# Ten of the row gathers go from GpSimd to SyncE, and the output's stores from SyncE to ScalarE

**Trace summary.** One profiled execution on the slowest core, in us unless ns is written; L12 is line 12 of the kernel. 1 busy time (PEld: TensorE's weight loads), 2 busy tenths in 40 slices (PEclk: granted clock), 3 DMA queues, 4 the chain that ended last, 5 costly groups with the idle time before them and its releaser, 6 DMA issues.

```text
span 917.5 us, 22733 instructions
## 1 busy us (share of the span) xinstructions
PE 837.2 (91%) x7458; PEld 630.9 (69%) x7458; DVE 680.9 (74%) x2760; ACT 162.6 (18%) x364; POOL 653.4 (71%) x698
## 2 busy tenths in 40 slices
PE   0599999999999999999999999999999999999986
PEld 0366767777777767677677677777677676777776
DVE  6877768778778778677687687787787776877656
ACT  3411111111111111111111111111111121121111
POOL 2577777777777777777777777777777677777770
PEclk9999999999999999999999999999999999999999
DMA  9433333333333333333333333333333333332230
GB/s 269 132 90 89 88 90 90 91 92 90 89 93 90 89 93 87 91 94 88 90 90 90 92 90 88 90 87 86 90 87 86 86 88 90 86 91 79 77 79 24
DMA packets 62131, 84.88 MB, mean 93 GB/s; under 512 B 13217, under 2 KB 50594, under 8 KB 61890
## 3 DMA queue, kind: packets, MB, share of 16 engines
q0 software_dynamic: 32352, 66.30, 27.8%
q1 hardware_dynamic: 15266, 9.99, 3.7%
q10 hardware_dynamic: 14400, 7.08, 2.9%
HBM read 79.32 MB, written 4.00 MB: 91 GB/s over the span
## 4 chain that ended last, share of the span: by engine, by line
PE 80%; DVE 10%; ACT 5%; issue 3%; DMA 1%; ACTq 0%; DVEq 0%; SPq 0%
PE p_gather L1050 45%; PE acc L1034 13%; PE p_even L1063 5%; PE p_even L1107 4%; ACT rows_pe L585 4%; PE p_odd L1107 4%; PE p_count L1041 3%; PE acc L1010 3%; DVE part L842 2%; DVE picks L762 2%; ACT sums L576 1%; DVE hT_m L786 1%; DMA x_sb<-in_x 1%; DVE onehot L753 1%; PE p_even L1085 1%
## 5 line engine op out<-in xcount | busy, mean ns | idle before, releaser
L457 POOL DMA_INDIRECT rows<-h_table,src_T x674 | 641.2, 951 | 222.9 <-issue 189.3
L1050 PE MATMUL p_gather<-h,picks 128*128 128x384 bf16 x2700 | 568.9, 329 | 19.4 <-ACT rows_pe L585 14.6
L762 DVE TENSOR_SCALAR picks<-src_h,pick_id 128x384 bf16<-128x384 f16 x900 | 350.2, 405 | 10.3 <-PE p_gather L1050 10.0
L1050 PEld LDWEIGHTS p_gather<-h,picks 128*128 128x128 bf16 x2700 | 237.6, 102 | 114.6 <-ACT rows_pe L585 21.2
L1034 PE MATMUL acc<-onehot,rows 128*128 128x112 bf16 x2022 | 230.0, 229 | 4.2 <-issue 2.6
L753 DVE TENSOR_SCALAR onehot<-iota_w,rel_T 128x112 bf16<-128x112 bf16 x782 | 204.1, 265 | 1.1 <-DVE rel_T L744 0.7
L1034 PEld LDWEIGHTS acc<-onehot,rows 128*128 128x128 bf16 x2022 | 141.7, 101 | 38.6 <-issue 13.2
L1041 PE MATMUL p_count<-onehot,one_col 128*128 128x112 bf16 x782 | 166.3, 213 | 0.2 <-ACT counts_T L592 0.2
L773 DVE TENSOR_TENSOR sums<-sums,acc 128x112 f32<-128x112 f32 x124 | 33.5, 270 | 165.2 <-ACT sums L576 150.1
L585 ACT ACTIVATE rows_pe<-p_gather 128x384 bf16<-128x384 f32 x108 | 52.9, 490 | 398.0 <-PE p_gather L1050 398.0
L576 ACT ACTIVATE sums<-acc 128x400 f32<-128x400 f32 (+3 forms) x125 | 62.3, 499 | 262.7 <-PE p_count L1041 262.7
(11 more groups left out here) (125 smaller groups left out, 324.4 us busy)
## 6 DMA issues: line engine op xcount, KB each, us to landing
rows<-h_table,src_T POOLq DMA_INDIRECT x674
src_b<-in_src ACTq DMA_DIRECT2D x36, 192.0 KB
nty_row<-in_node_type SPq DMA_DIRECT2D x1, 1562.5 KB
out<-outb SPq DMA_DIRECT2D x24, 64.0 KB, 1.8
h_table<-h SPq DMA_DIRECT2D x2, 672.0 KB
x_sb<-in_x SPq DMA_DIRECT2D x2, 448.0 KB, 6.9
h_table<-h SPq DMA_DIRECT2D x1, 576.0 KB
w_n<-in_L_gnn_W_node SPq DMA_DIRECT2D x1, 512.0 KB
```

The costliest lines, as they stand in the source:

```text
L457: return nc.gpsimd.indirect_dma_start(rows[:, slot].rearrange("p k d -> p (k d)"), None, table, bass.IndirectOffsetOnAxis(ap=idx, axis=0))
L762: nc.vector.tensor_scalar(picks[:, g % 2, j].rearrange("p (q e) -> p q e", q=PICK_GROUP), src_h[:, g % 2, :, 0:P], pick_id[:, j:j + 1], No ...
L1050: last = nc.tensor.matmul(p_rows, lhsT=picks[:, g % 2, j, q * P:(q + 1) * P], rhs=h3[:, j].rearrange("p k d -> p (k d)"), start=j == 0, st ...
```

**Old kernel.**

| what | value |
|---|---|
| time, median of 3 runs | 919.81 us (919.3 to 921.61) |
| profiled execution, its own time | 919.21 us |
| its span | 917.5 us |
| TensorE matmul busy | 837.2 us (91%), 7458 matmuls |
| VectorE busy | 680.9 us (74%) |
| GpSimd busy | 653.4 us (71%) |
| ScalarE busy | 162.6 us (18%) |
| TensorE picking rows (L1050), 2700 matmuls | 568.9 us |
| chain of work that ended last | PE 80%, DVE 10%, ACT 5%, issue 3%, DMA 1% |

**Computes.**

```python
h = jnp.maximum(_layernorm(x, axis=-1), 0.0)
hW = jnp.einsum('nd,tdf->tnf', h, W_edge) + b_edge[:, None, :]
msg = hW[etypes, src]                                   # one row per edge
seg = dst * T + etypes
counts = jax.ops.segment_sum(jnp.ones(msg.shape[0]), seg, num_segments=N * T)
msg = msg / counts[seg][:, None]                        # mean per (node, edge type)
agg = jax.ops.segment_sum(msg, dst, num_segments=N)
hN = jnp.einsum('nd,tdf->tnf', h, W_node) + b_node[:, None, :]
x = x + relu(hN[ntypes, jnp.arange(N)] + agg)
```

**Patch.** Tiles 60, 130, ..., 690 leave GpSimd's list. SyncE loads their source indices into SBUF at the start, reads them eight at a time into registers, and issues one DMA of 768 bytes per row, 128 per tile, into two buffers of a tile each. TensorE waits for those rows by a semaphore of their own. The stores of the output move into ScalarE's program.

```diff
+SP_FIRST = 60
+SP_EVERY = 70
...
+    SP_TILES = list(range(SP_FIRST, NT - 24, SP_EVERY))
...
-    POOL_TILES = [t for t in range(NT) if not by_pe(t)]
+    POOL_TILES = [t for t in range(NT) if not by_pe(t) and t not in SP_TILES]
...
+        rows_sp = sb("rows_sp", [P, 2, 3 * D], BF16)
+        sp_src = sb("sp_src", [len(SP_TILES), P], I32)
...
+            sp.dma_start(sp_src[:], bass.AP(src.tensor, src.offset + SP_FIRST * P, [[SP_EVERY * P, len(SP_TILES)], [1, P]])).then_inc(s_spsrc, 16)
             sp.wait_ge(s_flag, 1)
             unordered = sp.value_load(flag[0:1, 0:1])
             with sp.If(unordered < 1):
-                for b in range(NB):
-                    n = NROW if b == LAST else P
-                    sp.wait_ge(s_final, b + 1)
-                    sp.dma_start(out[b * P:b * P + n], outb[0:n, b % 2]).then_inc(s_stored[b % 2], 16)
-                for k in range(2):
-                    sp.wait_ge(s_stored[k], 16 * ((NB + 1 - k) // 2))
+
+                src_reg = [sp.alloc_register(f"src{u}") for u in range(2 * REG_GROUP)]
+                sp.wait_ge(s_table, 16 * N_TAB)
+                sp.wait_ge(s_spsrc, 16)
+                for i, t in enumerate(SP_TILES):
+                    if i >= 2:
+                        sp.wait_ge(s_tile, SP_TILES[i - 2] + 1)
+                    for e in range(0, P, REG_GROUP):
+                        half = e // REG_GROUP % 2 * REG_GROUP
+                        sp.reg_load(src_reg[half:half + REG_GROUP], sp_src[i:i + 1, e:e + REG_GROUP])
+                        for q in range(REG_GROUP):
+                            row = sp.snap(src_reg[half + q], min_val=0, max_val=N - 1)
+                            sp.dma_start(rows_sp[e + q:e + q + 1, i % 2], table[ds(row, 1), :]).then_inc(s_sprow[i % 2], 16)
...
+            def store(b):
+                n = NROW if b == LAST else P
+                act.wait_ge(s_final, b + 1)
+                act.dma_start(out[b * P:b * P + n], outb[0:n, b % 2]).then_inc(s_stored[b % 2], 16)
...
+                    b, r = divmod(s - 66, STEP)
+                    if r == 0 and 0 <= b < LAST - 1:
+                        store(b)
                     if s == STEP * (LAST - 1) + DONE + 4:
                         base_out(LAST - 1)
                 base_out(LAST)
+                for b in range((NT - 66) // STEP + 1, NB):
+                    store(b)
+                for k in range(2):
+                    act.wait_ge(s_stored[k], 16 * ((NB + 1 - k) // 2))
...
-                if by_pe(t):
+                if t in SP_TILES:
+                    i = SP_TILES.index(t)
+                    pe.wait_ge(s_sprow[i % 2], 16 * P * (i // 2 + 1))
+                    of = rows_sp[:, i % 2].rearrange("p (k d) -> p k d", k=3)
+                elif by_pe(t):
```

More of the change, by code:

```diff
@@ L74, in by_pe @@
         return t % PE_EVERY == 0 and t // PE_EVERY < G_TILES
+    SP_TILES = list(range(SP_FIRST, NT - 24, SP_EVERY))
+    assert not [t for t in SP_TILES if by_pe(t)]
     def pool_tiles_before(t):
-        return t - min(-(-t // PE_EVERY), G_TILES)
-    POOL_TILES = [t for t in range(NT) if not by_pe(t)]
+        return t - min(-(-t // PE_EVERY), G_TILES) - len([s for s in SP_TILES if s < t])
+    POOL_TILES = [t for t in range(NT) if not by_pe(t) and t not in SP_TILES]
     def last_tile_of_bank(k):
@@ L299, in gnn_program @@
         s_rows = sem("s_rows")
+        s_spsrc = sem("s_spsrc")
+        s_sprow = [sem(f"s_sprow{k}") for k in range(2)]
         s_ct = sem("s_ct")
```

**After the run.** New time over old: 1.0066, so slower.

| what | before | after |
|---|---|---|
| time, median | 919.55 us (919.26 to 921.61) | 926.39 us (924.47 to 927.0) |
| ratio to before, 95% interval | | 1.0066 [1.0045, 1.0087] |
| span of the profiled execution | 917.5 us | 924.9 us |
| TensorE matmul busy | 837.2 us | 838.4 us |
| GpSimd busy | 653.4 us | 645.3 us |

The kernel became 0.66% slower. TensorE has the same work; what it gained is one wait. These are the waits of the kernel after, over the whole run (waiter <- what it waited for: us in total, times, longest us); they answer to the earlier trace rows.

What follows compares the result with a forecast made beforehand. The prediction took TensorE to bound the kernel. A 2 us gain from fewer waits for GpSimd's rows and 2 us added by ScalarE's stores summed to about zero, giving 919.8 us, range 915 to 928.

Steps and rivals of the forecast that it cites:

- TensorE bounds the kernel and loses no work: In the tile loop: TensorE, busy 837.2 us of 917.5 us, sets the pace and keeps all its matmuls.
- relief of GpSimd gives 2 us: Before the tile matmuls: of 3.7 us under "issue", 2 us are waits for GpSimd's rows and count as gain.
- 12.8 us of work: On GpSimd: ten gathers fewer, each 0.946 us plus 0.33 us of pauses, take about 12.8 us from it.
- the first tile is due at 118 us: At tile 60, SyncE's first: TensorE needs its rows at 52.6 + 60 x 1.09 = 118 us.
- 32 to 60 us for a tile's rows: On SyncE, free at 46 us: 128 issues at 0.25 to 0.47 us, plus sixteen unpriced register loads, should just fit.
- the later tiles come in time: On SyncE after its first tile: later tiles are due every 76 us, against 32 to 60 us of issues each.
- The slower way that the prediction named: On SyncE: 80 us per tile, its tenth tile landing at 848 us instead of 803 us; kernel about 965 us.
- ScalarE's stores cost 2 us: On ScalarE: 25 added store issues, a few ahead of the eviction TensorE waits 14.6 us for, add 2 us.

**Why the prediction was wrong.**

The main cause of the slower kernel: SyncE delivered the first of its ten tiles, tile 60, late, because TensorE reaches that tile about 6 us before the time that the loop's mean pace gives. The last row landed at 117.4 us, TensorE came to tile 60 at 112.3 us, stood 5.3 us, and then ran at half clock for some microseconds, which cost about 2 us more. With the ten tiles fourteen positions later and nothing else changed, the kernel took 919.06 us, the time of before (ratio 1.0003 [0.9993, 1.0012]).

1. **That TensorE bounds the kernel and loses no work: right.** Its busy time is 837.2 us before and 838.4 us after, and a delay of its matmuls at tile 60 was still there, to a tenth of a microsecond, at tile 781.

2. **That relief of GpSimd gives 2 us: wrong.** The prediction read TensorE's unexplained waits ahead of the tile matmuls, 3.7 us in all, as waits for GpSimd's rows. They stayed, at 4.0 us, in the run in which GpSimd made ten gathers fewer and nothing was late. The ten gathers, some 9.5 us, went into GpSimd's own waits for TensorE: 42.2 us in that run, 33.6 us before, 28.9 us in the run with the stores moved alone. GpSimd already waited for TensorE, which bounds the kernel, and with less to do it only waited longer. (The 12.8 us of work that the prediction takes from GpSimd hold 3.3 us of pauses; its busy time fell by 8.1 us.)

3. **That the first tile is due at 118 us: the step that failed.** It was worked out with the mean pace of the whole loop, 1.09 us per tile. The first tiles are faster: the first 32 took 29.3 us (52.6 to 81.9), 0.92 us each, and the next 32 took 35.8 us (81.9 to 117.7), 1.12 us each. By the program the node matmuls of the first block begin in slot 32 and its products in slot 48 (a slot is the work on one tile), and until then TensorE has less to do in each slot. The trace of before had the answer, in the count matmuls that start before 113.2 us:

```profile
L1041 PE MATMUL p_count<-onehot,one_col x62: 210/213/213, 52.6 to 113.2; 128*128 128x112 bf16 x62
```

   The 62nd tile passes at 113.2 us; by the mean pace it would be 52.6 + 61 x 1.09 = 119.1 us. So tile 60 was due 6 us earlier than forecast. In the changed kernel TensorE stood ready for it at 112.3 us, and rows that would have been in time for 118 us came 5.3 us too late.

4. **That 32 to 60 us for a tile's rows, plus some register loads, "should just fit": loads and start mis-sized.** A row takes 0.42 us from one issue to the next, 54 us for 128 rows, within that range. The issue itself takes 0.225 us; the rest holds a register operation (0.044 us) and a register move (0.029 us) for the run-time address, and gaps. Sixteen register loads, which the prediction left unpriced, take 0.79 us each, 12.6 us. SyncE also began at 48.2 us and not at the 46 us counted, as the indices had to land in SBUF first. With 67 to 68 us from there, and 1.31 us for the last row to land, SyncE is ready at 117.4 us: by the forecast due time of 118 us it would have fitted, by half a microsecond. The Trainium skill, "DMA: Bandwidth & Descriptors", section "Latency and other measured facts", gives a register load (`tensor_load`) a floor of about 600 ns. The shortest here took 542 ns, a little below that, and the median 786 ns; the measurement decides. By that floor the sixteen loads would have been an estimated 9.6 us, and with the upper 60 us for the rows and 2 us to land, 46 + 60 + 9.6 + 2 = 117.6 us would have left almost nothing to 118 us.

5. **That the later tiles come in time: right.** Their spacing is some 78 us and SyncE needs 67 us, so only the first was late. The slower way that the prediction named, a SyncE too slow for every tile and a time near 965 us, did not come; the lateness was of one tile, and it was paid once.

6. **That ScalarE's stores cost 2 us: wrong.** With the stores moved and no tile on SyncE the kernel took 919.31 us (1.0002 [0.9992, 1.0011]), and TensorE's wait for ScalarE's evictions was 15.1 us against 14.6. This price and the gain of point 2 cancelled in the forecast sum, so two wrong terms left no trace in it.

7. **The price of the slow clock was not in the sum.** Behind the 5.3 us wait the granted clock was 0.50 from 117.4 to 122.0 us, and the tiles behind were 7.3 us late, 2 us more than the wait. The Trainium skill, "TensorE: Matmul & The Clock Gate", section "What's actually happening", says that an array that has stood idle is given 1.2 GHz and a busy one 2.4 GHz. The trace agrees: four picking matmuls took 1.50 us behind the wait and 0.82 us some 5 us later.

That 926.39 us lies inside the stated range of 915 to 928 us is luck: the sum had no wait in it, and the one slower kernel that the prediction priced, at 965 us, lies far outside.

**What to carry to other kernels.**

A transfer that must land at a certain tile needs the time of that tile in the trace, not the mean pace of the loop; the first tiles of a pipelined loop can have less work and come earlier, here 0.92 us each against 1.12 us later. Price a row-by-row gather from its whole period, register loads and address work included: here twice the length of the issue. And before an engine is relieved, look whether it already waits for the one that bounds the kernel.

**What the runs showed of the hardware.**

- A one-row transfer with a run-time address costs SyncE 0.42 us, of which the issue is 0.225 us; a load of eight registers 0.79 us; a tile of 128 rows 67 us. An indirect DMA for 128 rows keeps GpSimd busy for 0.95 us.
- The 1280 small transfers disturbed nothing that TensorE's pace shows: tiles 0 to 59 took 58.2 us before (52.6 to 110.8) and after (53.7 to 111.9), and tiles 65 to 781 took 785.1 us before (119.1 to 904.2) and 785.1 us after (127.5 to 912.6).
- The granted clock fell behind a standstill of 3.0 us too (0.58 over the next 4 us, with SyncE's tiles two positions later). The slow stretch cost about 1.3 us there and about 2 us behind the waits of 5.3 and 13.8 us. Behind the 3.0 us wait the kernel still came out only 3.4 us slower, and a 0.8 us wait of TensorE for VectorE that the other kernels have was missing.
